# A scan shared by three engines: C for GpSimd through a bank of its own, B copied two pairs ahead, most scans whole

## The diff under test

C for GpSimd no longer passes through banks 2 and 3: it goes through bank 5 in halves, each broadcast by TensorE and copied by ScalarE. Banks 2 and 3 carry C for VectorE's steps alone. Copies of B use three buffers and run two steps ahead. A scan is in halves only if GpSimd makes the product of that step or of the one before it (18 steps); the other 14 are one instruction of 1024. In the projection, exp and log of chunk 0 stand between the silu of chunks 1 and 2 with two more table loads, two of the low splits go to GpSimd, and the first scan stands in front of the last splits. In chunk 0, GpSimd has the products of steps 2 and 5 in place of 0 and 4, and its delta and du for the next chunk come at steps 3 and 7 in place of 1 and 4.

```diff
@@ -755,7 +755,7 @@
         got_flat = got[:, :, :, :, :].rearrange("p s t k c -> p (s t k c)")
 
         log_tmps = [got_flat[:, 0:L], XN[:, 1, :]]
-        Bs = [chunk_buffer(1), chunk_buffer(2)]
+        Bs = [chunk_buffer(1), chunk_buffer(2), g[:, 0:CHUNK]]
         dBu = [chunk_buffer(8), got_flat[:, L:L + CHUNK], chunk_buffer(3)]
         dus = [chunk_buffer(0), chunk_buffer(4)]
         prodg = sb("prodg", [P, TAPS, 4, C])
@@ -1115,13 +1115,19 @@
                 silu_z(c)
                 if 0 < c < NCHUNK - 1:
                     middle(c - 1)
+                if c == 1:
+                    nc.scalar.preload_act_table_set("natural_log_exp_and_others")
+                    softplus_exp(act, 0), softplus_log(act, 0)
+                    nc.scalar.preload_act_table_set("silu_and_others")
             nc.scalar.preload_act_table_set("natural_log_exp_and_others")
-            softplus_exp(act, 0), softplus_log(act, 0)
+            copy_b(act, 0)
+            act.wait_ge(pr["delta_ready"], 1)
+            act.wait_ge(pr["z_done"], 4)
+            state_exp(act, 0)
             middle(2)
-            copy_b(act, 0)
             high(3)
+            middle(3)
             softplus_exp(act, 1), softplus_log(act, 1)
-            middle(3)
 
         def project_first_vector(v):
             def preactivation(c):
@@ -1143,10 +1149,18 @@
                 v.wait_ge(pr["mid_done"], c + 1)
                 nc.vector.tensor_tensor(part, resid(c)[0:32, :], part, ALU.subtract).then_inc(pr["parts_ready"], 1)
 
-            preactivation(0), left(0), preactivation(1), low(0), left(1), preactivation(2), low(1), left(2)
+            preactivation(0), left(0), preactivation(1), left(1)
             project_delta(v, 0, 0)
             helped_du(v, 0)
+            preactivation(2), left(2)
+            state_scan(v, 0)
             left(3), low(2), preactivation(3), low(3)
+
+        def project_first_gpsimd(pool):
+            for c in range(2):
+                part = parts[0:32, c * CHUNK:(c + 1) * CHUNK]
+                pool.wait_ge(pr["mid_done"], c + 1)
+                nc.gpsimd.tensor_tensor(part, resid(c)[0:32, :], part, ALU.subtract).then_inc(pr["parts_ready"], 1)
 
         def project_scalar(act, b, between=nothing):
             def gated(c):
@@ -1313,7 +1327,7 @@
 
 
         LAST = NCHUNK * PAIRS
-        POOL_C = ((0, 4), (0, 4), (0, 4), (0, 2, 4))
+        POOL_C = ((2, 5), (0, 4), (0, 4), (0, 2, 4))
         ON_POOL = [c * PAIRS + j for c in range(NCHUNK) for j in POOL_C[c]]
         ON_DVE = [s for s in range(LAST) if s not in ON_POOL]
 
@@ -1323,7 +1337,9 @@
             ADDED += [s - 2] if s - 2 in ON_POOL else []
         assert len(ADDED) == LAST and all(ADDED[(c + 1) * PAIRS - 1] // PAIRS == c for c in range(NCHUNK))
 
-        c_copied, pool_hc_done, half_exp, half_h = (S["mmB_ready"], 1), (S["mmB_done"], 1), (S["mmT_done"], 1), (S["mmT_ready"], 1)
+        HALVED = [s for s in range(LAST) if s in ON_POOL or s - 1 in ON_POOL]
+        half_exp, half_h = (S["mmT_done"], 1), (S["mmT_ready"], 1)
+        c_half_psum, c_half_copied, pool_hc_done = (S["rng_done"], 1), (S["mmB_ready"], 1), (S["mmB_done"], 1)
 
         def after(engine, signal, n):
 
@@ -1333,12 +1349,13 @@
 
             return ADDED.index(s) + 3
 
-        def wait_c_read(engine, s):
-
-            if s in ON_DVE:
-                engine.wait_ge(sc["hc_done"], ON_DVE.index(s) + 2)
-            else:
-                after(engine, c_copied, ON_POOL.index(s) + 1)
+        def broadcast_c_half(pe, s, h):
+
+            k, c, j = ON_POOL.index(s), s // PAIRS, s % PAIRS
+            if k or h:
+                after(pe, c_half_copied, 2 * k + h)
+            nc.tensor.matmul(PS[:, 5, :], selb[:, 1, j, :], parts[:, c * CHUNK + h * BANK:c * CHUNK + (h + 1) * BANK],
+                             start=True, stop=True).then_inc(c_half_psum[0], 1)
 
         def add_first(pe, s):
 
@@ -1358,9 +1375,9 @@
 
             for j in range(PAIRS):
                 s = c * PAIRS + j
-                if s + 1 < LAST:
-                    wait_c_read(pe, s)
-                    broadcast(pe, c, j + 1, 1, 2, None)
+                if s in ON_DVE and s != ON_DVE[-1]:
+                    k = ON_DVE.index(s)
+                    broadcast(pe, c, ON_DVE[k + 1] - c * PAIRS, 1, 2, (sc["hc_done"], k + 2))
                 if s + 3 < LAST:
                     broadcast(pe, c, j + 3, 0, 0, (sc["b_used"], s + 4))
                 if j == 0:
@@ -1369,43 +1386,60 @@
                     add_first(pe, s)
                 if j >= 2 and s - 2 in ON_POOL:
                     add_first(pe, s - 2)
+                for h in range(2):
+                    if s + 2 - h in ON_POOL:
+                        broadcast_c_half(pe, s + 2 - h, h)
                 if c == NCHUNK - 1 and j in (5, 6):
                     output_first(pe, j - 5)
 
         def copy_b(act, s):
-            act.wait_ge(sc["dbu_done"], s + 1)
+            if s >= 3:
+                act.wait_ge(sc["dbu_done"], s)
+            elif s == 2:
+                for of in (xn_in[0][1], xn_in[1][0], xn_in[1][1]):
+                    act.wait_ge(of, 16 * 4)
             act.wait_ge(sc["b_psum"], s + 1)
-            nc.scalar.activation(Bs[s % 2], banks(0, 2), ACT.Copy).then_inc(sc["b_used"], 1)
-
-        def copy_c(act, s):
+            nc.scalar.activation(Bs[s % 3], banks(0, 2), ACT.Copy).then_inc(sc["b_used"], 1)
+
+        def copy_c(act, s, h):
             k = ON_POOL.index(s)
-            act.wait_ge(sc["c_psum"], s + 1)
+            after(act, c_half_psum, 2 * k + h + 1)
             if k >= 2:
                 act.wait_ge(sc["y_done"], added(ON_POOL[k - 2]))
-            nc.scalar.activation(Cs[k % 2], banks(2, 2), ACT.Copy).then_inc(c_copied[0], 1)
+            nc.scalar.activation(Cs[k % 2][:, half(0, h)], PS[:, 5, :], ACT.Copy).then_inc(c_half_copied[0], 1)
 
         def half(first, h):
             return slice(first + h * BANK, first + (h + 1) * BANK)
+
+        def state_exp(act, s):
+            c, j = s // PAIRS, s % PAIRS
+            if s - 1 in ON_POOL:
+                after(act, half_h, HALVED.index(s - 1) + 1)
+                nc.scalar.activation(PS[:, 6, :], dl[:, half(c * CHUNK, 0)], ACT.Exp, scale=negA[:, j:j + 1]).then_inc(half_exp[0], 1)
+                act.wait_ge(sc["h_done"], s + 2)
+                nc.scalar.activation(PS[:, 7, :], dl[:, half(c * CHUNK, 1)], ACT.Exp, scale=negA[:, j:j + 1]).then_inc(sc["exp_done"], 1)
+            else:
+                act.wait_ge(sc["h_done"], s + 2)
+                nc.scalar.activation(banks(6, 2), dl[:, c * CHUNK:(c + 1) * CHUNK], ACT.Exp,
+                                     scale=negA[:, j:j + 1]).then_inc(sc["exp_done"], 1)
 
         def helped_scalar(act, c):
             act.wait_ge(pr["delta_ready"], c + 1)
             for j in range(PAIRS):
                 s = c * PAIRS + j
+                if s:
+                    state_exp(act, s)
+                if s == 0:
+                    copy_b(act, 1)
+                if s + 2 < LAST:
+                    copy_b(act, s + 2)
                 for h in range(2):
-                    if h == 0 and s:
-                        after(act, half_h, s)
-                    elif h == 1:
-                        act.wait_ge(sc["h_done"], s + 2)
-                    nc.scalar.activation(PS[:, 6 + h, :], dl[:, half(c * CHUNK, h)], ACT.Exp,
-                                         scale=negA[:, j:j + 1]).then_inc(sc["exp_done"] if h else half_exp[0], 1)
+                    if s + 1 - h in ON_POOL:
+                        copy_c(act, s + 1 - h, h)
                 if c < 2 and j == 5:
                     softplus_exp(act, c + 2)
                 if c < 2 and j == 6:
                     softplus_log(act, c + 2)
-                if s + 1 < LAST:
-                    copy_b(act, s + 1)
-                if j and s - 1 in ON_POOL:
-                    copy_c(act, s - 1)
 
         def helped_gpsimd(pool, c):
             pool.wait_ge(sc["du_done"], c + 1)
@@ -1413,22 +1447,22 @@
                 s = c * PAIRS + j
                 pool.wait_ge(sc["b_used"], s + 2)
                 if s == 2:
-                    pool.wait_ge(pr["parts_ready"], NCHUNK)
+                    pool.wait_ge(pr["parts_ready"], 4)
                 if s > 2:
                     pool.wait_ge(sc["h_done"], s)
-                nc.gpsimd.tensor_tensor(dBu[s % 3], dus[c % 2], Bs[s % 2], ALU.mult).then_inc(sc["dbu_done"], 1)
+                nc.gpsimd.tensor_tensor(dBu[s % 3], dus[c % 2], Bs[s % 3], ALU.mult).then_inc(sc["dbu_done"], 1)
                 if j >= 2 and s - 2 in ON_POOL:
                     k = ON_POOL.index(s - 2)
                     pool.wait_ge(sc["h_done"], s + 1)
-                    after(pool, c_copied, k + 1)
+                    after(pool, c_half_copied, 2 * k + 2)
                     nc.gpsimd.tensor_tensor(Cs[k % 2], states[j - 2], Cs[k % 2], ALU.mult).then_inc(pool_hc_done[0], 1)
```

(45 more changed lines are left out.)

## The program it belongs to

```python
xz = xn @ W_in.T
xin, z = jnp.split(xz, 2, axis=-1)
...
u = jax.nn.silu(jnp.swapaxes(xc, 1, 2))
x_dbl = u @ W_xproj.T
dt, Bm, Cm = jnp.split(x_dbl, [dt_rank, dt_rank + d_state], axis=-1)
delta = jax.nn.softplus(dt @ W_dt.T + b_dt)
A = -jnp.exp(A_log)

def step(h, xs):
    d_t, B_t, C_t, u_t = xs
    dA = jnp.exp(d_t[..., None] * A)
    h = dA * h + (d_t * u_t)[..., None] * B_t[:, None, :]
    y = jnp.einsum('bdn,bn->bd', h, C_t)
    return (h, y)
...
y = y + u * D
y = y * jax.nn.silu(z)
return y @ W_out.T
```

## Baseline

| what | value |
|---|---|
| measured, median of three runs | 957.45 us |
| the profiled execution's own time / its span | 956.84 / 955.0 us |
| VectorE busy / GpSimd busy / ScalarE busy over the span | 825.8 / 602.5 / 390.2 us |
| first scan of the first sample starts / last product starts | 179.11 / 302.91 us |
| granted TensorE clock, 210 to 241 and 241 to 272 us | 0.83, 0.83 |
| VectorE's product (L1466) waiting for a broadcast (L1240), 140 to 303 us | 5.4 us in 6 waits |
| VectorE's scans (L1453) waiting for dBu (L1419), the same stretch | 2.7 + 2.6 + 0.8 + 0.7 us in 8 waits |
| GpSimd's dBu into scratch (L1419) waiting for ScalarE's copy of B (L1378), 200 to 340 us | 8.9 us |

### Its profile

How to read it: one execution, slowest core, us unless ns; L and a number is a source line. 1 busy time by engine, 2 the same in 40 slices (tenths; PEclk the granted TensorE clock), 3 DMA queues, 4 the chain that set the end, 5 groups by cost and what they waited for, 6 DMA issues and landing times.

```text
span 955.0 us, 8719 instructions
## 1 busy us (share of the span) xinstructions
PE 742.9 (78%) x2526; PEld 345.8 (36%) x2527; DVE 825.8 (86%) x1204; ACT 390.2 (41%) x567; POOL 602.5 (63%) x553
## 2 busy tenths in 40 slices
PE   3445979566677896787776887858399999999996
PEld 1222323111111234443442544324345444444443
DVE  4889867888988688989998989974999999999796
ACT  1130165767674554111101121111098577767730
POOL 1100121689885277777777777777777777777774
PEclk9767989778979997557566565657588999999998
DMA  5000016000000421221221222235384655544522
GB/s 129 0 0 1 0 34 137 2 1 0 0 1 0 106 52 48 53 53 47 52 52 49 52 50 53 53 94 150 98 193 113 167 141 126 141 130 118 119 75 58
DMA packets 32789, 65.66 MB, mean 69 GB/s; under 512 B 12304, under 2 KB 13584, under 8 KB 31760
## 3 DMA queue, kind: packets, MB, share of 16 engines
q1 hardware_dynamic: 16768, 32.13, 14.4%
q0 software_dynamic: 15360, 31.49, 13.0%
q10 hardware_dynamic: 624, 1.59, 0.7%
HBM read 54.95 MB, written 3.67 MB: 61 GB/s over the span
## 4 chain that ended last, share of the span: by engine, by line
DVE 32%; PE 21%; POOL 17%; issue 11%; ACT 3%; DMA 1%; DVEq 0%; POOLq 0%; ACTq 0%
POOL got L827 14%; PE PS L1802 7%; DVE scratch L1302 6%; PE PS L863 3%; DVE PS L1299 3%; DVE scratch L1788 2%; DVE prodg L838 2%; PE PS L1585 2%; DVE G L1453 2%; PE PS L1255 2%; DVE scratch L1307 2%; DVE coef L1453 1%; PE PS L1240 1%; DMA got<-corner_table,idx_slot 1%; DVE prodg L843 1%
## 5 line engine op out<-in xcount | busy, mean ns | idle before, releaser
L827 POOL DMA_INDIRECT got<-corner_table,idx_slot x405 | 395.0, 975 | 123.4 <-issue 119.8
L1240 PE MATMUL PS<-parts,selb 96*128 96x512 bf16 (+1 forms) x256 | 103.2, 531 | 97.6 <-DVE scratch L1302 41.5
L1802 PE MATMUL PS<-scratch,UZ 128*128 128x512 f32 (+1 forms) x288 | 136.0, 623 | 2.9 <-DVE scratch L1788 2.9
L863 PE MATMUL PS<-ln_g,w 128*128 128x32 f32 x576 | 109.2, 359 | 0.0
L863 PEld LDWEIGHTS PS<-ln_g,w 128*128 128x128 f32 x576 | 106.8, 286 | 0.0
L869 ACT ACTIVATE G<-PS 128x32 f32 (+1 forms) x32 | 6.2, 195 | 230.0 <-PE PS L863 229.9
L827 POOL DMA_INDIRECT got<-corner_table,idx_all x75 | 75.4, 1006 | 34.9 <-issue 21.6
L1240 PEld LDWEIGHTS PS<-parts,selb 96*128 96x128 bf16 x256 | 21.9, 114 | 207.1 <-DVE scratch L1302 58.6
L1780 ACT ACTIVATE scratch<-UZ,knot 128x512 f32<-128x512 f32 (+1 forms) x128 | 81.6, 708 | 0.4
L1802 PEld LDWEIGHTS PS<-scratch,UZ 128*128 128x128 f32 (+1 forms) x288 | 54.3, 197 | 72.9 <-issue 51.5
L1302 DVE TENSOR_TENSOR_SCAN scratch<-scratch,carry,PS 128x1024 f32<-128x1024 f32 x32 | 75.1, 2347 | 1.1
(11 more groups left out here) (381 smaller groups left out, 1353.7 us busy)
## 6 DMA issues: line engine op xcount, KB each, us to landing
UZ<-dense_rows SPq DMA_DIRECT2D x24, 512.0 KB, 5.7
got<-corner_table,idx_slot POOLq DMA_INDIRECT x405, 3.1
UZ<-dense_rows SPq DMA_DIRECT2D x96, 64.0 KB, 2.3
XN<-ln_g SPq DMA_DIRECT2D x6, 256.0 KB, 5.2
got<-corner_table,idx_all POOLq DMA_INDIRECT x75
X<-in_x SPq DMA_DIRECT2D x4, 256.0 KB
corner_table<-scratch SPq DMA_DIRECT2D x2, 512.0 KB, 5.2
UZ<-scratch SPq DMA_DIRECT2D x4, 256.0 KB, 4.5
```

Source lines behind the costliest of these rows:

```text
L827: pool.indirect_dma_start(got[:, slot, tap, :, :].rearrange("p k c -> p (k c)"), None, tables[b], bass.IndirectOffsetOnAxis(ap=index[:, ta ...
L863: last = nc.tensor.matmul(group_psum(slot), w3[:, t, :], colgs[slot][:, t * C:t * C + C], start=False, stop=(t == n - 1))
L1240: last = nc.tensor.matmul(PS[:, first + n, :], selb[:, which, j, :], parts[:, bass.ds(i * CHUNK + n * BANK, BANK)], start=True, stop=True)
L1802: last = nc.tensor.matmul(PS[:, n % 4, :], steps[rows, j, :, :].rearrange("p b c -> p (b c)"), ramps[k][rows, j, :], start=(j == 0), stop= ...
```

## On the chip

New time over old: 1.0143, so slower.

The kernel got slower: 971.85 us median (969.84 to 972.3) against 957.71 us before, a ratio of 1.0143 with a 95% interval of 1.0116 to 1.017. The profiled execution took 969.84 us, its span is 968.0 us, 13.0 us more than before.

The account below looks back on a forecast made before the run. The prediction took VectorE to bound the scan, busy 28.08 us of a 31.0 us stretch. Per chunk about 4.7 us lost against 2.9 won, some 6 us over four, gave 963 us, range 952 to 973.

Parts of the forecast that it names:

- Slower, by late exponentials: Scan: ScalarE copies B and half of C before the next exponential, delaying scans; chance of a slower kernel 0.56.
- About 6 us net in the steady steps: Four chunks of the scan: about 4.7 us lost against 2.9 won in each, nearly 2 us net, some 6 us over four.
- 1.1 us behind each step of GpSimd's: Scan after a GpSimd step: starts at 3.75 us, where the scan before it ended at 2.65, so 1.1 us lost.
- 0.5 to 1.5 us in front: Scan of a GpSimd step: 0.5 us lost, and 1.0 us more where GpSimd's product is added first.
- four times 4.7: Loss over four chunks: about 4.7 us in a chunk with two GpSimd steps, with the gate filling 0.7 us.
- 2.9 us: Gain per chunk: 1.0 us from whole scans and at most 1.9 us from waits for C and dBu.
- 1.04 us for four broadcasts: TensorE after VectorE's last product: four broadcasts take 1.04 us, ahead of the sum's matmuls (1.08 us) and the half.
- the earlier start wins nothing: Start of the scan: scan 0 moves forward, but B of step 1 waits for a later split, so nothing is won.
- The other side: Scan: ScalarE's copies find halves ready, new waits vanish, 2.9 us a chunk stay won: 946 us; chance of faster 0.27.

## Review

### Why the prediction was right in direction and too small

The prediction was 963 us, some 6 us slower than before; the kernel took 971.85 us, 14.1 us slower.

A step here is one of the 32 pairs of states and chunks that the scan goes through. In nine steps GpSimd makes the product, and C comes to it in two halves. A wait "in front" holds up the scan of such a step, a wait "behind" the scan of the step after it. The steady steps reach from the scan of step 2, the first of the nine, to VectorE's last product.

The main cause, in one sentence: the change made ScalarE copy B and halves of C in front of the next exponential, and TensorE sent these only after waiting for VectorE's last product, so ScalarE stood still and VectorE behind it; with only TensorE's order changed, so that halves and B leave ahead of that wait, the kernel took 950.72 us in place of 971.85. ScalarE's copies of halves stood 17.1 us for TensorE with the change, and not at all then.

- **Slower, by late exponentials: right.** The prediction said that a half of C, sent behind four broadcasts and the sum's matmuls, would hold up ScalarE and the scan. In the trace VectorE stands 17.7 us for exponentials after step 2's scan, where no such wait was listed before. Sending the halves first on TensorE and copying them first on ScalarE brought 955.43 us; sending them first alone, 960.71 us.

- **About 6 us net in the steady steps: right as a sum, not in its places.** It priced 1.1 us behind each step of GpSimd's and 0.5 to 1.5 us in front. Measured after step 2's scan: 12.3 us in front (seven waits, the longest 3.64 us), 3.3 us behind (three waits), 2.1 us at whole scans. At step 8 the second half left TensorE at 221.19 us and ScalarE began its copy at 221.62, while the scan that came late ran on to 222.23; so no wait stood behind it. The total was priced at four times 4.7, that is 18.8 us, and 17.7 us came. The stretch from step 2's scan to the last product grew by 5.8 us, or 7.0 with the product of step 0 that had moved out of it. The sum itself slipped: four times 4.7 less 2.9 us are 7.2 us, not some 6, and its terms as printed make at most 4.5 us a chunk, not 4.7. Neither slip explains the 14.1 us.

- **The longest waits in front came where TensorE ran at half its clock.** The prediction took 1.04 us for four broadcasts. At 226.8 us they took that, at a granted clock of 1.00 (2.4 GHz), after a stretch of 5.4 us in which TensorE had been busy 2.59 us. At 213.56 us they took 1.89 us, at 0.50 (1.2 GHz), after 5.7 us in which TensorE had done nothing. Ahead of three of the seven waits in front the four broadcasts took 1.89 us, and these three were 2.53, 2.53 and 3.64 us; the other four were 0.17 to 1.78 us. By the Trainium skill ("TensorE: Matmul & The Clock Gate", "Wait — 56ns, not 53.3ns?") matmuls of 512 columns start 426.7 ns apart at the lower level and 215.7 ns at the higher, which makes a difference of 0.84 us for four by estimate; the trace agrees, with 0.85 us.

- **Nothing lost outside the steady steps: this is the step that failed.** The prediction put "the earlier start wins nothing" at zero, though it named the later B of step 1, and it did not price the end. Of the 13.0 us between the two traces 5.62 us lie ahead of step 2's scan and 2.09 us behind the last product, against 5.83 us in the steady steps.

- **Ahead of step 2's scan** two causes meet. Step 1's scan began 4.4 us later, at 186.19 us in place of 181.75. Two more table loads, an exp and a log in front of the later silu put ScalarE back (its last load begins at 170.36 us for 166.01), and the first scan, standing 4.64 us for its dBu, held back the splits that step 1's B needed; 0.6 to 1.0 us of this was there before the changed code began. Then step 2's scan stood 2.52 us for an exponential behind a late half, a wait in front that the prediction had priced at 0.5 to 1.5 us.

- **What the start alone costs is not independent.** With the old start put back alone the kernel took 967.3 us, 4.6 us less, or 3.7 us against the kernel before as measured with each. But step 2's scan came only 0.9 us earlier there, since it then stood 4.55 us for its exponential, and no trace shows where the rest was gained. With the halves of C sent and copied first, the same step back brought 955.17 us in place of 955.43, which is no difference, although step 2's scan came 3.2 us earlier. Where the later start is caught up in that kernel was not settled; its steady stretch is 3.7 us shorter than that of the kernel with the old start, which waits more for exponentials there (11.9 against 7.9 us). The late halves are the larger cost with either start: sent and copied first they gave 16.4 us with the new one (15.6 us against the kernel before as measured with each) and 12.1 us with the old one.

- **The end, not priced: 2.1 us.** From the last product to the normalisation of the next layer it took 13.62 us in place of 11.53. VectorE waited 3.3 us there for the output's matmuls, 1.1 us before; TensorE came late with them, four taking 1.92 us at 311.30 (granted clock 0.50) where they took 1.05 us at 299.29 (1.00) in the kernel before. With the halves sent and copied first this stretch took 11.54 us again.

- **The other side: the mechanism was sound.** The prediction put 946 us to the case that the halves are ready in time. With halves and B sent early it is 950.72 us, 7 us faster than before the change: the whole scans, the free banks and the deeper copies together do pay, and the order in which TensorE sent things hid it. The steady stretch was 10.3 us shorter than before there, 9.1 us by like work, with 3.0 us of waits for exponentials left; 11.6 us had been priced as won.

On the table loads of the new start: the loads here took 1.28 us each. By the Trainium skill ("ScalarE: Activation LUTs", "What ACT_TABLE_LOAD costs") a load takes about 1283 ns and a drain of about 1380 ns beside it. The length of the load agrees; the drain does not show, since the load at 158.70 us follows a log that ended at 158.69 and the next silu starts at 160.00, 0.02 us behind the load.

### What to carry to other kernels

On an engine that works in order, a copy made ahead of time is ahead only if its source is: before moving a copy in front of critical work, look on the sending engine for what its own queue waits for, and put the sends that need nothing in front of the one that waits. Price the start and the end of a pipelined stretch by their own chains, as the steady steps are priced. And take back two suspected costs together as well as one by one: here the new start cost 4.6 us while the halves came late, and nothing once they came early.

### What the runs showed of the hardware that was not expected

The low split of 32 partitions by 1024 took 2.13 and 3.21 us on GpSimd (L1163), against 1.20 us on VectorE. A multiply of 128 by 1024 took GpSimd 2.35 us, so a quarter of the partitions brought next to nothing; the types differ too (the split reads and writes bf16, the multiply is f32 throughout), and no run takes the two apart. The longer one began together with a VectorE multiply of two SBUF operands (L1473).
